# Projection weight kept over its scale and summed by VectorE; transposes one batch later in each block

**Trace summary.** How to read it: one execution, slowest core, us unless ns; L and a number is a source line. 1 busy time by engine, 2 the same in 40 slices (tenths; PEclk the granted TensorE clock), 3 DMA queues, 4 the chain that set the end, 5 groups by cost and what they waited for, 6 DMA issues and landing times.

```text
span 177.2 us, 2217 instructions
## 1 busy us (share of the span) xinstructions
PE 163.3 (92%) x704; PEld 135.1 (76%) x704; DVE 121.7 (69%) x153; ACT 95.8 (54%) x220; POOL 62.3 (35%) x78
## 2 busy tenths in 40 slices
PE   7989999968884999499999999999999999999793
PEld 2889987737683988288888888888888888888583
DVE  3589999995976599994979287929761477034533
ACT  2154793999629967009970898079806950310000
POOL 3000089199999049302460156006600660000000
PEclk9999999999999699999999999999999999999999
DMA  5999999990029931990498039901660167013124
GB/s 167 255 245 251 243 204 207 227 212 13 0 48 390 372 141 60 235 381 34 125 271 320 0 101 248 362 3 63 191 226 0 63 167 247 0 59 118 59 93 148
DMA packets 31340, 29.01 MB, mean 164 GB/s; under 512 B 1728, under 2 KB 22496, under 8 KB 31328
## 3 DMA queue, kind: packets, MB, share of 16 engines
q1 hardware_dynamic: 30256, 28.07, 58.1%
q10 hardware_dynamic: 1008, 0.79, 1.6%
q0 software_dynamic: 64, 0.00, 0.0%
HBM read 20.47 MB, written 8.39 MB: 163 GB/s over the span
## 4 chain that ended last, share of the span: by engine, by line
PE 63%; DVE 19%; POOL 8%; issue 4%; DVEq 0%
PE out_ps L677 32%; PE hid_ps L646 10%; PE hid_ps L652 10%; PE hid_ps L660 10%; DVE xT L426 8%; POOL x_res L285 4%; POOL x_res L288 4%; DVE x_sum L479 2%; DVE x_sum L441 2%; DVE x_cut L466 1%; DVE x_res L522 1%; DVE x_df L502 1%; DVE coef L443 1%; DVE wT_lo L541 1%; DVE xT L456 1%
## 5 line engine op out<-in xcount | busy, mean ns | idle before, releaser
L677 PE MATMUL out_ps<-wT_lo,hid 128*128 128x512 f32 (+1 forms) x144 | 52.4, 372 | 4.9 <-DVE wT_lo L541 4.0
L677 PE MATMUL out_ps<-wT_hi,hid 128*128 128x512 f32 (+1 forms) x144 | 52.1, 370 | 0.0
L302 POOL TENSOR_TENSOR x_lo<-xT,x_cut 128x256 fp32r<-128x256 f32 x40 | 30.6, 800 | 57.9 <-DVE x_cut L493 57.9
L322 ACT ACTIVATE xT<-xT,coef,q_scale 128x256 f32<-128x256 f32 x64 | 33.4, 591 | 8.7 <-DVE coef L443 5.9
L522 DVE SCALAR_TENSOR_TENSOR x_res<-out_ps,x_res 128x512 f32<-128x512 f32 x31 | 21.0, 682 | 23.3 <-PE out_ps L677 23.3
L677 PEld LDWEIGHTS out_ps<-wT_lo,hid 128*128 128x128 f32 x144 | 28.2, 196 | 10.1 <-DVE wT_lo L541 4.6
L350 ACT ACTIVATE hid_ps<-hid_ps 128x512 f32<-128x512 f32 x24 | 13.9, 579 | 37.0 <-PE hid_ps L652 37.0
L677 PEld LDWEIGHTS out_ps<-wT_hi,hid 128*128 128x128 f32 x144 | 28.2, 196 | 4.2
L426 DVE STREAM_TRANSPOSE xT<-x_in 128x1024 f32<-128x1024 f32 x15 | 30.4, 2031 | 0.0
L646 PE MATMUL hid_ps<-x_hi,w_hi 128*128 128x512 f32 x96 | 23.0, 391 | 4.5 <-DVE hid L515 2.5
L646 PEld LDWEIGHTS hid_ps<-x_hi,w_hi 128*128 128x128 f32 x96 | 17.9, 188 | 9.2 <-issue 2.9
(11 more groups left out here) (53 smaller groups left out, 140.9 us busy)
## 6 DMA issues: line engine op xcount, KB each, us to landing
x_res<-in_x SPq DMA_DIRECT2D x8, 1024.0 KB, 7.4
out<-x_res SPq DMA_DIRECT2D x31, 256.0 KB, 2.8
x_in<-in_x SPq DMA_DIRECT2D x20, 256.0 KB, 5.1
x_in<-in_x SPq DMA_DIRECT2D x20, 128.0 KB, 4.9
w_sb<-in_L_cond_W SPq DMA_DIRECT2D x5, 256.0 KB, 5.4
x_res<-in_L_ffn_weight SPq DMA_DIRECT2D x4, 256.0 KB, 5.8
x_res<-in_L_ffn_rram_variation SPq DMA_DIRECT2D x4, 256.0 KB, 7.8
w_sb<-in_L_cond_W ACTq DMA_DIRECT2D x1, 256.0 KB, 3.1
```

The source lines that it names most:

```text
L302: nc.gpsimd.tensor_tensor(x_lo[:, s, k, cols], xT[:, s, k, cols], x_cut[:, n % 2, k], ALU.subtract).then_inc(s_x_lo, 1)
L322: nc.scalar.activation(part, part, ACT.Identity, bias=coef[:, n, k:k + 1], scale=q_scale[:, n, k:k + 1]).then_inc(s_xs, 1)
L677: mm = nc.tensor.matmul(bank[:, cols], hid[:, b % 2, k, c * P:(c + 1) * P], w[:, k, cols], start=(k == 0 and w is wT_lo), stop=(k == KD - ...
```

**Starting point.**

| what | value |
|---|---|
| median of 3 runs | 177.9 us (177.32 to 180.44) |
| the profiled execution: its own time, its span | 178.95 us, 177.2 us |
| TensorE matmul busy | 163.3 us, 92% |
| VectorE busy | 121.7 us, 69% |
| ScalarE busy | 95.8 us, 54% |
| GpSimd busy | 62.3 us, 35% |
| granted TensorE clock, mean of the span | 0.988 |

**Reference program.**

```python
q_emb = relu(cond @ W3 + b3)                                  # 16 x 512
h = (n * x + x.sum(axis=1, keepdims=True)) * q_emb[:, None]   # x: 16 x 256 x 512 fp32, n = 256
h = relu(h @ W2 + b2)
x_q = ternary_quantize(h, 0.33, 0.5)          # 0.5 above the threshold, -0.5 below its negative, else 0
w_q = ternary_quantize(weight, 0.2, 0.6)      # 512 x 512
out = x + einsum("bsd,od->bso", x_q, w_q + rram_variation)
```

**Change tried.**

- GpSimd multiplies the variation by 1/0.6 in four pieces; the variation is loaded before the weight. VectorE then adds the comparison above the threshold and subtracts the sum from the comparison below it, two instructions for each half. The result is the negated weight over 0.6, and `finish` multiplies by -0.5 * 0.6 instead of 0.5. The scratch tile `w_gt` is gone, and the first residual load no longer waits for the summed weight.
- GpSimd's W2 subtraction waits for all four cut chunks; the lower part of x of batches 4 and 5 moves from VectorE (`rest`) to GpSimd (`split`).
- VectorE transposes both weight halves in a row and batches 6 and 7 behind both lower halves; in each block it transposes one batch later than before, and `differ` and `finish` take other places.
- ScalarE takes the thresholds of block 0 and the sums and scales of each block in another order.

```diff
@@ -116,7 +118,6 @@
 
         w_in = blocks_view(slice(0, TILES))
         r_in = blocks_view(slice(TILES, 2 * TILES))
-        w_gt = blocks_view(slice(2 * TILES, 3 * TILES))
         w2_cut = x_cut[:].rearrange("p h k n -> p (h k n)").rearrange("p (k m c) -> p k m c", k=KD, m=KD)
 
         hid_ps = [psum(f"hid_ps{m}", [P, TOK]) for m in range(4)]
@@ -181,9 +182,9 @@
         s_direct = sem("direct_block_hidden_ready")
         s_out_ps = sem("out_product_ready")
         s_out = sem("out_tile_ready")
-        s_cmp = sem("weight_compared")
-        s_wsub = sem("weight_below_taken")
-        s_wsum = sem("weight_summed")
+        s_r_over = sem("rram_over_weight_scale")
+        s_upper = sem("weight_above_added")
+        s_ternary = sem("weight_below_less_sum")
         s_wT = sem("weight_transposed")
         s_whi = sem("weight_hi_ready")
         s_wlo = sem("weight_lo_ready")
@@ -236,15 +237,15 @@
                     sp.dma_start(x_in[q * BLK:(q + 1) * BLK, 0, b * NB:(b + 1) * NB],
                                  x_split[2, q, :, b * NB:(b + 1) * NB]).then_inc(s_x_third[b], DMA)
             for q in range(QUADS):
+                sp.dma_start(r_in[q * BLK:(q + 1) * BLK], rram_split[q]).then_inc(s_r, DMA)
+            for q in range(QUADS):
                 sp.dma_start(w_in[q * BLK:(q + 1) * BLK], weight_split[q]).then_inc(s_w, DMA)
-            for q in range(QUADS):
-                sp.dma_start(r_in[q * BLK:(q + 1) * BLK], rram_split[q]).then_inc(s_r, DMA)
             sp.wait_ge(s_tr, 3)
             load_pair(3)
             sp.wait_ge(s_tr, 5)
             load_pair(4)
-            sp.wait_ge(s_wsum, 8)
             load_res(0)
+            sp.wait_ge(s_ternary, 2)
             load_res(1)
             sp.wait_ge(s_wT, 2)
             load_res(2)
@@ -272,25 +273,15 @@
             pool.dma_start(b2_col[:], b2_chunks).then_inc(s_b2, DMA)
 
             for k in range(KD):
-                pool.wait_ge(s_w2_cut, k + 1)
+                pool.wait_ge(s_w2_cut, KD)
                 for m in PAIRS:
                     nc.gpsimd.tensor_tensor(w2_lo[:, k, m], by_chunk(w2_sb)[:, k, m], w2_cut[:, k, m], ALU.subtract
                                             ).then_inc(s_w2_rest, 1)
 
-            for h in range(2):
-                rows = [slice(r, r + OB // 8) for r in range(h * OB // 2, (h + 1) * OB // 2, OB // 8)]
-                pool.wait_ge(s_cmp, 2 * h + 2)
-                pool.wait_ge(s_r, QUADS * DMA)
-                for r in rows:
-                    nc.gpsimd.tensor_tensor(r_in[:, r], r_in[:, r], w_in[:, r], ALU.subtract).then_inc(s_wsub, 1)
-                for i, r in enumerate(rows):
-                    pool.wait_ge(s_wsub, 4 * h + i + 1)
-                    nc.gpsimd.tensor_tensor(r_in[:, r], r_in[:, r], w_gt[:, r], ALU.add).then_inc(s_wsum, 1)
-            for k in range(KD):
-                pool.wait_ge(s_w2_lo, k + 1)
-                for m in PAIRS:
-                    nc.gpsimd.tensor_tensor(w2_df[:, k, m], w2_hi[:, k, m].bitcast(F32), w2_lo[:, k, m].bitcast(F32),
-                                            ALU.subtract).then_inc(s_w2_df, 1)
+            pool.wait_ge(s_r, QUADS * DMA)
+            for r in range(0, OB, OB // 4):
+                nc.gpsimd.tensor_scalar(r_in[:, r:r + OB // 4], r_in[:, r:r + OB // 4], 1.0 / SC_W, None, ALU.mult
+                                        ).then_inc(s_r_over, 1)
 
             def split(n):
                 b = n // 2
@@ -301,6 +292,14 @@
                 for k in range(KD):
                     nc.gpsimd.tensor_tensor(x_lo[:, s, k, cols], xT[:, s, k, cols], x_cut[:, n % 2, k],
                                             ALU.subtract).then_inc(s_x_lo, 1)
+
+            split(4)
+            split(5)
+            for k in range(KD):
+                pool.wait_ge(s_w2_lo, k + 1)
+                for m in PAIRS:
+                    nc.gpsimd.tensor_tensor(w2_df[:, k, m], w2_hi[:, k, m].bitcast(F32), w2_lo[:, k, m].bitcast(F32),
+                                            ALU.subtract).then_inc(s_w2_df, 1)
 
             for n in range(FIRST + 2, B):
                 split(n)
@@ -378,11 +377,11 @@
                 act.wait_ge(s_wT, h + 1)
                 nc.scalar.copy(wT_hi[:, :, cols], wT[:, :, cols]).then_inc(s_whi, 1)
 
+            threshold(0, (0, 1))
             scale_summed(4)
-            threshold(0, (0, 1))
+            threshold(0, (2, 3))
             scale_summed(5)
             upper(4)
-            threshold(0, (2, 3))
             upper(5)
             for k in range(KD):
                 act.wait_ge(s_w2_rest, 2 * (k + 1))
@@ -395,12 +394,11 @@
                 first = 2 * b + 2
                 if first < B:
                     accumulate(first)
+                    scale(first)
                 turn(b, 0)
                 if first < B:
-                    scale(first)
+                    accumulate(first + 1)
                 turn(b, 1)
-                if first < B:
-                    accumulate(first + 1)
                 turn(b, 2)
                 if first < B:
                     scale(first + 1)
@@ -502,12 +500,6 @@
                 nc.vector.scalar_tensor_tensor(x_df[:, s, :, cols], x_lo[:, s, :, cols].bitcast(F32), -A,
                                                x_cut[:, n % 2], ALU.mult, ALU.add).then_inc(s_x_df, 1)
 
-            def rest(n):
-                s, cols = slot_of(n)
-                dve.wait_ge(s_cut, n - FIRST + 1)
-                nc.vector.tensor_tensor(x_lo[:, s, :, cols], xT[:, s, :, cols], x_cut[:, n % 2],
-                                        ALU.subtract).then_inc(s_x_lo, KD)
-
             def hidden(b, m):
                 dve.wait_ge(s_three, KD * (b - DIRECT) + m + 1)
                 if m == 0:
@@ -519,19 +511,21 @@
                 tile = x_res[:, res_tile(b, c)]
                 dve.wait_ge(s_x_res[b], DMA)
                 dve.wait_ge(s_out_ps, TILES * b + c + 1)
-                nc.vector.scalar_tensor_tensor(tile, out_ps[c][:], SC_X, tile, ALU.mult, ALU.add).then_inc(s_out, 1)
-
-            def compare_weight(h):
+                nc.vector.scalar_tensor_tensor(tile, out_ps[c][:], -SC_X * SC_W, tile, ALU.mult, ALU.add).then_inc(s_out, 1)
+
+            def add_ternary(h):
                 rows = slice(h * OB // 2, (h + 1) * OB // 2)
                 dve.wait_ge(s_w, QUADS * DMA)
-                nc.vector.tensor_scalar(w_gt[:, rows], w_in[:, rows], TH_W, SC_W, ALU.is_gt, ALU.mult).then_inc(s_cmp, 1)
-                dve.wait_ge(s_cmp, 2 * h + 1)
-                nc.vector.tensor_scalar(w_in[:, rows], w_in[:, rows], -TH_W, SC_W, ALU.is_lt, ALU.mult
-                                        ).then_inc(s_cmp, 1)
+                dve.wait_ge(s_r_over, 2 * (h + 1))
+                nc.vector.scalar_tensor_tensor(r_in[:, rows], w_in[:, rows], TH_W, r_in[:, rows],
+                                               ALU.is_gt, ALU.add).then_inc(s_upper, 1)
+                dve.wait_ge(s_upper, h + 1)
+                nc.vector.scalar_tensor_tensor(r_in[:, rows], w_in[:, rows], -TH_W, r_in[:, rows],
+                                               ALU.is_lt, ALU.subtract).then_inc(s_ternary, 1)
 
             def transpose_weight(h):
                 rows = slice(h * OB // 2, (h + 1) * OB // 2)
-                dve.wait_ge(s_wsum, 4 * (h + 1))
+                dve.wait_ge(s_ternary, h + 1)
                 nc.vector.transpose(wT[:, :, COLS[h]].rearrange("p j (n t) -> p n j t", t=BLK),
                                     r_in[:, rows].rearrange("p n (r j) -> p n j r", r=BLK)).then_inc(s_wT, 1)
 
@@ -563,47 +557,42 @@
             sum_batch(4)
             transpose_batch(5)
             sum_batch(5)
-            compare_weight(0)
             cut(4)
-            compare_weight(1)
+            add_ternary(0)
             cut(5)
-            rest(4)
-            rest(5)
+            add_ternary(1)
             transpose_weight(0)
+            transpose_weight(1)
+            lower_weight(0)
+            lower_weight(1)
             transpose_batch(6)
-            lower_weight(0)
-            transpose_weight(1)
             transpose_batch(7)
-            lower_weight(1)
             dve.wait_ge(s_th, 2)
             for c in range(TILES):
                 finish(0, c)
             differ(4)
             cut(6)
+            finish(1, 0)
             differ(5)
+            finish(1, 1)
             cut(7)
+            finish(1, 2)
             transpose_batch(8)
-            finish(1, 0)
-            finish(1, 1)
-            differ(6)
-            transpose_batch(9)
-            finish(1, 2)
             finish(1, 3)
             for m in range(KD - 1):
                 hidden(DIRECT, m)
             for b in range(DIRECT + 1, BLOCKS):
                 first, ahead = 2 * b + 2, 2 * b + 4
                 hidden(b - 1, 3)
+                differ(2 * b)
+                if ahead - 1 < B:
+                    transpose_batch(ahead - 1)
                 differ(2 * b + 1)
```

(8 more changed lines are left out.)

**After the run.** The kernel now needs 3.3% less time.

The changed kernel takes 171.8 us (171.52 to 173.22, 4 runs) against 178.2 us for the kernel before beside it: a ratio of 0.967, 95% interval 0.960 to 0.975. The profiled execution's own time is 171.52 us, its span 169.7 us against 177.2. The ratios in this document leave out runs more than 1.5% above a kernel's fastest, so some of the kernel before's runs with the lowest clock are not in them; medians are of all runs.

A forecast was written before the change was run, and what follows sets the result against it. TensorE was taken to bound the kernel, with only waits before 75 us movable: 8.5 us waits plus 1.5 clock, less 2 for x_lo and 2 for the remaining start wait, gives 6 us: 172.0 us, range 168.5 to 175.0.

The forecast's parts named there:

- The steady blocks do not move: TensorE never waits from 75 to 166 us, so only its 8.5 us of waits before 75 us can move.
- transposes one batch later that starve each steady block: TensorE waits for x's upper part, 2 us in five blocks, making about 182 us; slower given 0.05.
- The weight is early enough: Projection weight ready before the lower pass ends at 50 us; both halves run without a gap, ending 4.0 us of waits.
- The hidden tile follows at once: Ahead of block 3, later transposes let the hidden tile follow without TensorE's 2.5 us wait.
- the wait for x's upper part: At the start, 2.0 us before; upper pass still starts near 40.5 us, so 2 us remains, taken off the gain.
- the new wait for x's lower part: Lower pass waits for GpSimd's x_lo until about 46 us instead of 44.15; 2 us off the gain.
- GpSimd's scaling of the variation: Four scalings of 512 elements at 1.2 us each, beginning at 33 to 34 us, ending near 39.
- VectorE's four passes over the weight: VectorE sums the weight in four passes at the start, estimated 5 us.
- Block 3 begins: After the projection, block 3 starts near 69 us instead of 75.
- The clock was a term of the weight gap alone: The slice behind the weight waits shows clock 0.90; perhaps 1.5 us to gain there.

**Why the prediction was right, and where it was not.**

The main cause of the measured outcome, 178.2 to 171.8 us: TensorE lost 8.5 us in waits between 38 and 75 us and now loses 2.6, because the projection weight is summed at 41.9 us instead of 50.7, and because VectorE reaches block 2's hidden tile before TensorE needs it. With only these two things done to the kernel before (half of GpSimd's weight additions left out, and the new order of work in the blocks) it took 171.5 us. With the block orders alone it took 175.9, with the early weight alone 175.1.

- **The steady blocks do not move.** The prediction said that only the waits before 75 us can move, since TensorE never waits from 75 to 166 us. Right: the stretches 66 to 86 and 86 to 106 us are full in the changed kernel, 20.00 of 20 us. The way named in which it could have ended slower, transposes one batch later that starve each steady block, did not happen.
- **The weight is early enough.** The forecast was that both projection halves run without a gap from 50 us. They run from 49.2 us, 96 matmuls in 14.95 us without a break.
- **The hidden tile follows at once.** This was put down to the later transposes, and the changed kernel with the old block orders shows that it hangs on the orders: there VectorE does a difference, a transpose and two residual tiles first, and TensorE waits 2.5 us for the hidden tile although the weight is early. The transposes were not moved by themselves, so their share among the moved operations is not shown.
- **The sizes in the start were off, and cancelled in part.** The prediction took 2 us off the gain for the wait for x's upper part and 2 us for the new wait for x's lower part; they measured 0.9 and 1.7, so the waits gave 5.9 us and not 4.5. That the first fell from 2.0 to 0.9 is not shown to be the change's doing: in five other kernels that keep the old start, the upper pass began between 39.6 and 40.8 us, one trace each, against 40.4 before and 39.7 with the change. GpSimd's scaling of the variation began at 31.1 us, not 33 to 34, as the W2 subtraction ahead of it ended earlier than forecast; a piece took 1.53 us, not 1.2. VectorE's four passes over the weight took 6.45 us (1.54 + 1.52 + 1.74 + 1.65), not 5. Block 3 begins at 67.8 us where about 69 was said.
- **The clock was a term of the weight gap alone, and that step failed.** The prediction gave it 1.5 us, behind the weight waits. The size was right for the profiled pair: 64 projection matmuls took 12.87 us there, and 11.4 us in two kernels in which they start behind a short wait at full clock. But the experiments show that the fall does not belong to that gap. With half of GpSimd's weight additions left out, or with the gaps up to the second projection half filled with matmuls of zeros, the clock fell instead behind the wait for the hidden tile, and block 3's upper pass took 5.5 us instead of the 3.9 that it takes behind that wait at full clock. Nor does a gap decide it alone: a mean clock of 1.00 was seen in 10 of the 38 runs of the kernel before beside the experiments, in 6 of 34 runs of the four kernels with one of the two gaps left open, and in 14 of 18 runs of the three with neither (all gaps filled, both edits together, the change). So the fall becomes rare when both gaps go, and closing one is not enough. The 1.6 us that such a fall costs are what the early weight alone came out worse than its waits said; the changed kernel with the old block orders came out 2.6 us worse, and 1.6 of them are the fall.
- **The total of 172.0 us** was met to 0.2 us, and that is in part luck. By the profiled spans the gain was 7.5 us, by the medians 6.4, against 6 predicted: the clock does not fall in every run of the kernel before. Its counted runs at mean clock 1.00 took 176.3 to 177.9 us, and with every idle gap filled with matmuls of zeros its median was 177.4; the changed kernel's three runs at 1.00 took 171.5 to 171.8. That leaves 5.6 to 5.7 us for waits, near the 5.9 of the traces, and 0.7 to 0.8 us for the clock. So the waits gave over 1 us more than forecast, and the clock, as it counts in the medians, about 0.7 us less.

That VectorE sums the weight, and that the weight is kept over its scale, is one way to an early weight; that this way in itself is faster than another was not shown.

**What to carry to other kernels.**

When one engine is full through the steady part, look at its idle gaps ahead of that part, list them with what ended each, and follow each releaser's own queue: here one gap was GpSimd's sixteen operations, the other was a difference, a transpose and two residual tiles that VectorE did ahead of the tile that TensorE waited for. Price the clock over all idle gaps and not for the one behind which a single trace shows its fall, and look at the clock of every run: here closing one of two gaps left that cost in place. Filling gaps with matmuls of zeros told the clock's cost from the wait's.

**What the runs showed of the hardware.**

- Behind an idle gap of 2.5 us TensorE resumed at clock 1.00 and was granted 0.50, its 1.2 GHz level, soon after (0.90 and then 0.50 in the two stretches after 56 us of the kernel with the block orders alone). Between 38 and 86 us the fall came behind one gap of 2.5 us or the other in these traces, not both; why the gap ahead of block 3 shows none in the kernel before is not shown. Shorter gaps mostly passed: the changed kernel's of 0.9 and 1.7 us show no fall in its trace, but one of its four runs had a mean clock of 0.99 (173.22 us), and in the kernel with the block orders alone the clock also fell to 0.50 at 10 to 12 us, in matmuls that resumed at 9.55 us behind a wait of 0.6. The Trainium skill, "TensorE: Matmul & The Clock Gate", Part 1, says that the throttled clock is the default state and that activity releases it; the traces agree, with 0.63 over 72 to 76 us behind an open gap and 1.00 over block 3's upper pass when the gap was filled with zeros.
- VectorE's operations took longer while GpSimd worked: the cut of x 1.21 us against 0.69, the difference of 1024 elements 1.39 against 1.22, and the weight's passes of 1024 elements 1.52 to 1.74. The Trainium skill, "SBUF — State Buffer", Who interferes with whom, names a cause for passes with two inputs: a VectorE instruction with two SBUF inputs contends with a GpSimd instruction that reads SBUF. The trace agrees in direction; no run here took GpSimd's work away from these passes, so the cause is not shown.
- A GpSimd scaling of 512 elements took 1.53 us (6.12 / 4) in the changed kernel, against 2.84 / 4 = 0.71 us for a subtraction of 256 in the steady part of the kernel before, begun beside a transpose on VectorE: about the same for an element, although it reads one operand and not two.
